# One group's convolution moved beside the chunk loop, and its first taps from GpSimd to ScalarE

**Trace summary.** One profiled execution on the slowest core, in us unless ns is written; L12 is line 12 of the kernel. 1 busy time (PEld: TensorE's weight loads), 2 busy tenths in 40 slices (PEclk: granted clock), 3 DMA queues, 4 the chain that ended last, 5 costly groups with the idle time before them and its releaser, 6 DMA issues.

```text
span 209.0 us, 3749 instructions
## 1 busy us (share of the span) xinstructions
PE 162.4 (78%) x907; PEld 121.3 (58%) x907; DVE 142.2 (68%) x454; ACT 120.8 (58%) x334; POOL 137.1 (66%) x215
## 2 busy tenths in 40 slices
PE   0179972197538999599999999999999769699930
PEld 0146631053223666466877778777878558699820
DVE  2695799999954458288897888898987631544400
ACT  2047595428655469878878778778776342334310
POOL 2371689885968525375779798888976743036883
PEclk9999997559755579999999999999999988999996
DMA  5800050100611241612433525256040100503342
GB/s 140 271 2 0 28 149 0 50 3 9 188 50 50 84 155 45 178 40 69 158 119 108 166 70 174 76 184 180 18 121 22 36 8 21 160 3 30 35 38 25
DMA packets 19615, 17.04 MB, mean 82 GB/s; under 512 B 4062, under 2 KB 14444, under 8 KB 19601
## 3 DMA queue, kind: packets, MB, share of 16 engines
q1 hardware_dynamic: 17648, 15.56, 24.9%
q0 software_dynamic: 1952, 1.32, 4.7%
HBM read 12.24 MB, written 4.50 MB: 80 GB/s over the span
## 4 chain that ended last, share of the span: by engine, by line
POOL 27%; DVE 21%; PE 21%; issue 19%; DMA 5%; POOLq 2%; ACT 1%; SPq 1%; DVEq 0%; ACTq 0%
DVE late L1206 6%; POOL slots_dram L534 4%; DVE acc L1206 4%; PE bank L1112 4%; POOL xdt L493 3%; POOL xw L486 3%; POOL dxs L494 3%; POOL rs L514 3%; POOL rms L503 3%; PE bank L1126 3%; DMA x_all<-in_x 2%; POOL msq L498 2%; PE bank L864 2%; POOL out_rows L586 2%; PE bank L855 2%
## 5 line engine op out<-in xcount | busy, mean ns | idle before, releaser
L586 POOL DMA_INDIRECT out_rows<-raw,tok x10 | 15.6, 1556 | 9.6 <-ACT raw L821 6.8
L680 ACT ACTIVATE late<-csb,ncs_all 128x128 f32<-128x128 f32 x64 | 20.3, 400 | 0.0
L737 ACT ACTIVATE late<-bank,par 128x256 f32<-128x256 f32 x28 | 12.7, 473 | 12.0 <-PE bank L995 12.0
L534 POOL DMA_INDIRECT slots_dram<-rowS,sloti x14 | 14.6, 1041 | 5.9 <-issue 5.9
L688 ACT ACTIVATE y_off<-bank,ex_all 128x64 f32<-128x64 f32 x64 | 14.7, 317 | 5.7 <-PE bank L941 5.6
L885 PE MATMUL bank<-ident,cv 128*128 128x128 f32 x32 | 8.7, 361 | 12.0 <-ACT cv L628 7.5
L949 PE MATMUL bank<-xdt,m_t 128*128 128x64 f32 x128 | 17.3, 281 | 0.6 <-issue 0.6
L949 PEld LDWEIGHTS bank<-xdt,m_t 128*128 128x128 f32 x128 | 16.3, 200 | 1.7 <-issue 1.5
L498 POOL TENSOR_TENSOR msq<-ssq,eps_sum 128x1 f32<-128x1 f32 x16 | 5.0, 310 | 17.8 <-ACT junk L700 17.8
L995 PE MATMUL bank<-xfT,wo 128*128 128x256 f32 x56 | 15.4, 397 | 0.1
L1320 DVE SCALAR_TENSOR_TENSOR state<-state,ex_all,bank 64x64 f32<-64x64 f32 x64 | 13.5, 267 | 2.8 <-PE bank L941 2.8
(11 more groups left out here) (176 smaller groups left out, 480.3 us busy)
## 6 DMA issues: line engine op xcount, KB each, us to landing
csb<-cs_dram SPq DMA_DIRECT2D x16, 256.0 KB, 3.5
w1s<-in_w SPq DMA_DIRECT2D x8, 256.0 KB, 3.6
w2s<-in_w SPq DMA_DIRECT2D x8, 256.0 KB, 4.0
x_all<-in_x SPq DMA_DIRECT2D x4, 256.0 KB, 5.0
bc_dram<-cv SPq DMA_DIRECT2D x4, 256.0 KB, 2.4
bcT<-bc_dram SPq DMA_DIRECT2D x16, 64.0 KB, 2.6
out_rows<-outrow SPq DMA_DIRECT2D x7, 128.0 KB
slots_dram<-fill SPq DMA_DIRECT2D x1, 645.0 KB, 5.5
```

The source lines that it names most:

```text
L534: pool.indirect_dma_start(slots_dram, bass.IndirectOffsetOnAxis(ap=sloti[:, j:j + 1], axis=0), rowS[:, j, :], None, bounds_check=SLOTS - 1 ...
L586: pool.indirect_dma_start(out, bass.IndirectOffsetOnAxis(ap=tok[:, t:t + 1], axis=0), yrow[:, t, :], None, bounds_check=T - 1, oob_is_err= ...
L680: last = act.activation(decay[:, k, h * P:(h + 1) * P], csb[:, k, h * P:(h + 1) * P], ACT.Exp, bias=ncs_all[:, bass.ds(c * H + h, 1)])
```

**Timings so far.**

- median of 3 runs (lowest, highest): 214.27 us (211.29, 214.48)
- the profiled execution's own time: 211.06 us
- its span in the profile: 209.0 us
- PE busy: 162.4 us (78%)
- DVE busy: 142.2 us (68%)
- POOL busy: 137.1 us (66%)
- ACT busy: 120.8 us (58%)
- TensorE clock granted, 35 to 50, 50 to 65 and 65 to 80 us: 0.57, 0.66, 0.66
- TensorE clock granted, 80 to 160 us: 1.00
- DVE busy, 35 to 50 us: 14.72 of 15 us

**Task.**

```python
xn = layernorm(x) * ln_w + ln_b
zxbcdt = xn @ in_proj_w.T                      # z 256, xBC 384, dt 4 columns
xBC = silu(conv_causal_4_taps(xBC) + conv_b)   # each channel by itself
xs, Bm, Cm = split(xBC)                        # 256, 64, 64
dt = softplus(dt + dt_bias); A = -exp(A_log)
y = ssd(xs * dt, dt * A, Bm, Cm) + D_skip * xs # a scan over the sequence
yg = rmsnorm(y * silu(z)) * norm_w
x = x + layernorm(x) + yg @ out_proj_w.T       # both residuals
x = x + ffn(layernorm(x))                      # top-1 of 8 experts, at most 160 rows each;
                                               # the other rows go through a shared layer
```

**Modification.** The last group's convolution leaves the part before the loop: its projection and ScalarE's reads stand in pair 0, its taps in pairs 0 and 1, its silu, gate and transposes at the end of pair 1; VectorE copies the result before pair 2. GpSimd's taps are gone: ScalarE makes the first tap of every block straight into the accumulator, and VectorE adds three taps for each, nine a group. The steps of the series follow one another with a single tap between them. The z projections and gates of groups 1 and 2 move ahead of the loop, and GpSimd's additions to x (`add_ln`) of groups 1 to 3 move beside the pairs. Not shown are new bank numbers, the buffer for the gathered rows, which no longer shares memory with the first taps, and the earlier load of chunks 0 and 1.

```diff
 SLOT_PARTS = ((0, 2), (2, 6), (6, ST))
-TAPS_V = (3, 3, 2)
+TAPS_V = (3, 3, 3)
 TAP_COUNT = (0, 3, 6)
...
 EPS = 1e-5
-LATE_Z = ((1,), (2, 3))
+ACC_OF = (0, 1, 0, 0)
 FAR = 1 << 20
...
-            return (4 if g == 0 else 5) + p
+            return (4 if g < G - 1 else 5) + p
+
+        def xbc_bank(g, m):
+            return (1 if g < G - 1 else 5) + m
+
+        def turn_bank(g, j):
+            return 6 + j % 2 if g < G - 1 else 7 - j % 2
...
+            sp_q.wait_ge(bc_stored, 16 * (G - 1))
+            sp_q.wait_ge(xs_ready, NT - GT)
+            pair(1)
+            store_bc(G - 1)
             sp_q.wait_ge(bc_stored, 16 * G)
             sp_q.wait_ge(xs_ready, NT)
-            for i in range(1, 3):
-                pair(i)
+            pair(2)
             with sp_q.Fori(3, PAIRS - 2) as i:
...
-            def first_taps(g):
-
-                m = NB - 1
-                pool.wait_ge(raw_ready, g * NB + m + 1)
-                if g:
-
-                    pool.wait_ge(tap_done, (g - 1) * SC + TAP_COUNT[m] + 1)
-                pool.tensor_tensor(tap0[:, m, :], raw[:, m, g * GW:(g + 1) * GW], col(C_CONVW + m * TAPS).to_broadcast([P, GW]),
-                                   ALU.mult).then_inc(tap0_step, 1)
-                pool.tensor_tensor(tap1[:, :], raw[:, m, g * GW + 1:(g + 1) * GW + 1], col(C_CONVW + m * TAPS + 1).to_broadcast([P, GW]),
-                                   ALU.mult).then_inc(tap0_step, 1)
-                pool.wait_ge(tap0_step, 2 * g + 2)
-                pool.tensor_tensor(tap0[:, m, :], tap0[:, m, :], tap1[:, :], ALU.add).then_inc(tap01_ready, 1)
-
...
-            pool.wait_ge(par_in, 16)
-            first_taps(0)
+            for g in range(G):
+                ln1_factor(0, g)
             pool.memset(fill[:, :, :], 0.0).then_inc(const0, 1)
...
-            add_ln(G - 1)
+            add_ln(1)
             pair(0)
-
+            add_ln(2)
+            pool.wait_ge(xs_ready, NT - GT)
+            pair(1)
+            add_ln(3)
             pool.wait_ge(xs_ready, NT)
-            for i in range(1, 3):
-                pair(i)
+            pair(2)
             with pool.Fori(3, PAIRS - 1) as i:
...
                 act.wait_ge(raw_ready, g * NB + m + 1)
-                if g:
-
-                    act.wait_ge(tap_done, (g - 1) * SC + TAP_COUNT[m] + 1)
-                act.activation(tap0[:, m, :], raw[:, m, g * GW:(g + 1) * GW], ACT.Copy, scale=col(C_CONVW + m * TAPS)).then_inc(tap0_ready, 1)
+                if g >= 2:
+
+                    act.wait_ge(cv_ready, (g - 2) * NB + m + 1)
+                act.activation(acc[ACC_OF[g]][:, m, :], raw[:, m, g * GW:(g + 1) * GW], ACT.Copy, scale=col(C_CONVW + m * TAPS)).then_inc(tap0_ready, 1)
...
             take_xnT(0)
+            take_channel(0, 0)
+            take_raw(0, 1)
             take_xnT(1)
-            take_raw(0, 0)
+            first_tap(0, 1)
+            take_channel(0, 2)
             take_xnT(2)
-            first_tap(0, 0)
-            take_raw(0, 1)
+            take_channel(1, 0)
             take_xnT(3)
-            first_tap(0, 1)
-            take_raw(0, 2)
-            take_channels(1)
+            take_channel(1, 1)
+            take_channel(1, 2)
             act.wait_ge(sp_step, 2)
...
             gate(0)
-            take_channels(2)
+            take_channel(2, 0)
             take_xs(0)
+            take_channel(2, 1)
+            take_channel(2, 2)
             silu_conv(1)
-            take_raw(3, 0)
-            first_tap(3, 0)
-            take_raw(3, 1)
-            first_tap(3, 1)
-            take_raw(3, 2)
             act.wait_ge(cs_turned, 1)
             act.activation(csT[:, :], bank[0][0:NT * H, 0:P], ACT.Copy).then_inc(csT_ready, 1)
+            gate(1)
             take_xs(1)
             silu_conv(2)
-            take_xs(2)
-            silu_conv(3)
+            gate(2)
             act.activation(ex_all[:, :, :].rearrange("p a n -> p (a n)"), sums[:, :, :].rearrange("p a n -> p (a n)"), ACT.Exp).then_inc(sums_exp, 1)
...
                     chunk_decay(2 * i + 2, 0, i + 1)
-                if isinstance(i, int) and i < 2:
-                    for g in LATE_Z[i]:
-                        gate(g)
+                if isinstance(i, int) and i == 0:
+                    take_channel(G - 1, 0)
+                    take_channel(G - 1, 1)
...
                     hidden(i - 2, 3)
+                if isinstance(i, int) and i == 0:
+                    take_channel(G - 1, 2)
                 if not last:
...
                     chunk_decay(2 * i + 3, 1, i + 1)
+                if isinstance(i, int) and i == 1:
+                    silu_conv(G - 1)
+                    gate(G - 1)
                 if begun(i):
...
                     pe.wait_ge(raw_ready, (g - 1) * NB + m + 1)
-                pe.matmul(bank[1 + m][:, :], win[:, DI + m * P:DI + (m + 1) * P], xnT[:, g * GW:(g + 1) * GW], start=True, stop=True).then_inc(xbc_done, 1)
+                if g == G - 1:
+
+                    pe.wait_ge(z_read, 2 * g)
+                    pe.wait_ge(xs_ready, GT * g)
+                pe.matmul(bank[xbc_bank(g, m)][:, :], win[:, DI + m * P:DI + (m + 1) * P], xnT[:, g * GW:(g + 1) * GW], start=True, stop=True).then_inc(xbc_done, 1)
...
                 for p in range(2):
-                    if g >= 2:
-
+                    if g == G - 1:
+                        pe.wait_ge(raw_ready, g * NB + p + 1)
+                    elif g:
                         pe.wait_ge(z_read, (g - 1) * 2 + p + 1)
...
                         pe.wait_ge(xs_ready, t - 1)
-                    to = bank[6 + j % 2]
+                    to = bank[turn_bank(g, j)]
                     for m in range(2):
...
             turn_xn(0)
+            xbc_proj(0, 0)
+            xbc_proj(0, 1)
             turn_xn(1)
-            xbc_proj(0, 0)
+            xbc_proj(0, 2)
             turn_xn(2)
-            xbc_proj(0, 1)
+            xbc_proj(1, 0)
             turn_xn(3)
-            xbc_proj(0, 2)
+            xbc_proj(1, 1)
+            xbc_proj(1, 2)
             for g in range(G):
                 dt_proj(g)
-            for m in range(NB):
-                xbc_proj(1, m)
             z_proj(0)
...
             pe.matmul(bank[0][:, 2 * w:3 * w], ones[:, :], a_all[:, :], start=True, stop=True).then_inc(sums_done, 1)
-            for m in range(NB):
-                xbc_proj(3, m)
+            z_proj(1)
             pe.wait_ge(cs_ready, 1)
...
             turn_cv(1)
+            z_proj(2)
             turn_cv(2)
-            turn_cv(3)
             pe.wait_ge(consts, 15)
...
                 diag(2 * i, 0)
-                if isinstance(i, int) and i < 2:
-                    for g in LATE_Z[i]:
-                        z_proj(g)
+                if isinstance(i, int) and i == 0:
+                    xbc_proj(G - 1, 0)
+                    xbc_proj(G - 1, 1)
+                if isinstance(i, int) and i == 1:
+                    z_proj(G - 1)
+                if isinstance(i, int) and i == 2:
+
+                    pe.wait_ge(xs_ready, NT)
                 if begun(i - 1):
...
                     hidden(i - 2, 3)
+                if isinstance(i, int) and i == 0:
+                    xbc_proj(G - 1, 2)
                 project(2 * i, 0)
+                if isinstance(i, int) and i == 1:
+
+                    pe.wait_ge(z_read, 2 * G)
+                    turn_cv(G - 1)
                 if begun(i - 1):
...
-                first = TAPS - TAPS_V[m]
-                if k == first:
-
-                    if m < NB - 1:
-                        dve.wait_ge(tap0_ready, g * (NB - 1) + m + 1)
-                    else:
-                        dve.wait_ge(tap01_ready, g + 1)
-                    if g >= 2:
-
-                        dve.wait_ge(cv_ready, (g - 2) * NB + m + 1)
+                if k == 1:
+
+                    dve.wait_ge(tap0_ready, g * NB + m + 1)
                 else:
-                    dve.wait_ge(tap_done, g * SC + TAP_COUNT[m] + k - first)
-                to = acc[g % 2][:, m, :]
-                before = tap0[:, m, :] if k == first else to
-                dve.scalar_tensor_tensor(out=to, in0=raw[:, m, g * GW + k:(g + 1) * GW + k], scalar=col(C_CONVW + m * TAPS + k), in1=before,
+                    dve.wait_ge(tap_done, g * SC + TAP_COUNT[m] + k - 1)
+                to = acc[ACC_OF[g]][:, m, :]
+                dve.scalar_tensor_tensor(out=to, in0=raw[:, m, g * GW + k:(g + 1) * GW + k], scalar=col(C_CONVW + m * TAPS + k), in1=to,
                                          op0=ALU.mult, op1=ALU.add).then_inc(tap_done, 1)
-            dve.wait_ge(par_in, 16)
             stats(0)
+            normalise(0)
             stats(1)
-            normalise(0)
             stats(2)
...
-            for k in range(1, TAPS):
-                tap(0, 0, k)
-            tap(0, 1, 1)
+            dve.wait_ge(par_in, 16)
+            for m in range(NB):
+                for k in range(1, TAPS):
+                    tap(0, m, k)
```

(135 more changed lines are left out.)

**Effect.** New time over old: 0.9944, so faster.

| | before | after |
|---|---|---|
| median of 20 runs | 213.01 us | 210.30 us |
| lowest, highest | 209.69, 216.23 us | 207.90, 212.80 us |
| profiled execution, its own time | 211.06 us | 210.23 us |
| its span | 209.0 us | 208.3 us |

The ratio after to before is 0.9944, with a 95% interval of 0.9918 to 0.9970. The kernel became faster by about half a per cent; a gain of about 11 us had been forecast. (Executions over 1.5% above the fastest of their kernel are left out of every ratio in this document, which is why this one is nearer to 1 than the two medians are.)

What follows compares the result with a forecast made beforehand. The prediction took the chain of waits through VectorE to bound the 64 us before chunk 0. Winning 13 to 16 us there, less 2 to 5 us, gave about 11 us below 214.27 us: 202.5 us, between 196 and 209.

Steps and rivals of the forecast that it cites:

- The forecast's own sum: Whole kernel: 13 to 16 us won before the loop, less 2 to 5 us, about 11 us below 214.27 us.
- The first part: Ahead of the loop: shorter VectorE work starts chunk 0 at 48 to 51 us, 13 to 16 us earlier.
- The net loss in pairs 0 and 1: Pairs 0 and 1: added taps, reads and the convolution's end, less relief from z projections, give back 2 to 5 us.
- the late z projections: Beside the loop: they shrink from three groups to one, which offsets part of the loss in pairs 0 and 1.
- a wait of 2.13 us: The wait for the gate, 2.13 us before the change, claimed to shrink with the late z projections.
- From pair 3 on nothing changes: Loop from pair 3 on: no gain or loss was claimed there.
- The way to the other side: Pair 1: convolution's end stalls every engine over 10 us, VectorE's taps in the pairs take 1.5 us; ends at 216 us.

**Why the prediction was wrong.**

The forecast was 202.5 us, faster by over 2%; measured were 210.3 us, a ratio of 0.9944. (The forecast's own sum, 11 us less than 214.27 us, is 203.3 us; the 0.8 us between the two decide nothing here.)

**The main cause.** The shorter first part gave the loop over pairs of chunks a lead of 16.7 us at chunk 0 (its first matmul starts at 47.39 us instead of 64.13 us) and 19.2 us at chunk 4, and two things took it back between chunks 4 and 7. TensorE waited for the end of the last group's convolution, so that chunk 4 to chunk 5 took 13.8 us instead of 3.3 us: 10.5 us lost. In that wait TensorE was idle for 6.70 us and its granted clock fell from 0.98 to 0.50, where it stayed until about 102 us; chunk 5 to chunk 7 took 20.0 us instead of 12.25 us: 7.8 us lost. That leaves a lead of 1.0 us at chunk 7 (103.51 instead of 104.50 us), and the profiled spans differ by 0.7 us. With seven throwaway matmuls in that wait, and nothing else changed, the clock stayed at 1.00, chunk 5 to chunk 7 took 11.75 us, and the kernel took 202.67 us (ratio to before 0.9618). So the half clock was shown to hide about 7 us of the gain: 6.9 us by the ratios, (0.9944 - 0.9618) x 213, with 4 to 10 us possible by their intervals. That this kernel came within 0.2 us of the forecast is luck and does not make the forecast's sum right, as the next points show. In the forecast's own terms, measured by the lead: 13 to 16 us won ahead of the loop were 16.7 us; 2 to 5 us given back beside the loop were 7.9 us (the lead at chunk 5 was 8.8 us); nothing behind that was 7.8 us.

**The first part: right in its mechanism, a little too small.** The prediction had the series of short steps for dt done at 30 us, the last tap of the convolution before the loop at 43.5 us and chunk 0 at 48 to 51 us. The trace has 28.72, 41.72 and 47.39 us; from the last tap to chunk 0 it is 5.7 us, where 4.4 us had been carried over. The taps behind the series cost 0.75 us each as assumed, and GpSimd did nothing from 24 to 42 us. Before, the same instruction took 0.74 us with only a small operation of GpSimd beside it (at 42.03 us), 1.53 us beside a tap of GpSimd (at 49.97 us) and 1.41 us beside GpSimd's addition to x (at 58.34 us), which the prediction had put down to its taps too. The Trainium skill, "GPSIMD Engine Reference", section "Specifications", says that GpSimd shares its SBUF interfaces with VectorE and contends with VectorE instructions that have two SBUF inputs; the tap is one, and these rows agree with that. Not every operation of GpSimd costs so much: the first nine taps after the change took 0.76 us each (6.81 / 9) beside its small operations on 128x4 numbers and its memsets.

**The net loss in pairs 0 and 1: the step that failed first.** The prediction put at 2 to 5 us what the group moved beside the loop would give back, reckoning from the last tap: silu, gate, transposes and copies, 5 to 8 us, less what the late z projections and a wait of 2.13 us would no longer cost. It was 7.9 us from chunk 0 to chunk 5. The relief came: by chunk 4 the lead had grown by 2.5 us. The chain was sized well too (from 78.14 us, the end of the taps, to 84.23 us, the end of the copies, is 6.1 us). But TensorE's wait does not begin at the last tap. It begins when TensorE reaches the transposes in its own order, at 73.28 us, while VectorE still had chunk 3's sums and three taps to do: 4.9 of the 6.70 us lie before the last tap's end. The transposes added 3.5 us at half clock, and the next chunk's front (its first matmuls) stood behind both. Moving the transposes behind that front, in TensorE's order alone, brought it from 83.50 to 74.11 us and the time to 205.71 us (ratio to before 0.9799), although the clock fell there too. The front after that came only 4.0 us earlier (89.21 instead of 93.25 us): the transposes still stood ahead of it and could start no sooner (80.02 instead of 79.98 us), so what was won is the work that TensorE did ahead of them.

**"From pair 3 on nothing changes": the step that failed second.** Pair 2 had no term either. The prediction left out what the wait does to the work behind it, 7.8 us from chunk 5 to chunk 7. Behind an idle TensorE the matmuls of pairs 2 and 3 took up to 1.8 times as long: the first one of a front (two passes) took 0.79 us at 93.25 us, and 0.49 us at 103.51 us, when the clock was back; four small ones (eight passes of 128x128 by 128x64) took 1.80 us at 96.65 us, and 1.00 us at 71.58 us, before the wait. From chunk 7 to chunk 15 the two kernels do run in step (46.31 us before, 46.15 us after). The Trainium skill, "TensorE: Matmul & The Clock Gate", section "HAM oscillation — how this bites in real kernels", tells of the same effect: an engine that waits is throttled again, and its next burst starts cold. The trace agrees with it (0.98 to 0.50).

**The way to the other side.** The prediction named a stall of every engine for over 10 us at the convolution's end, together with taps at 1.5 us in the pairs. The stall came in part: chunk 4 to chunk 5 took 10.5 us longer, with TensorE idle for 6.70 us, ScalarE for 6.40 us, GpSimd for 4.16 us and VectorE for 2.60 us in one piece. The taps did not slow down so far: three took 2.31 to 2.89 us, 0.77 to 0.96 us each. The half clock stood in their place.

**What stays open.** With the last group's convolution put back ahead of the loop the kernel took 209.05 us (ratio to before 0.9824), and with ten throwaway matmuls there as well 208.23 us (0.9823). In the latter the half clock came back at other places, from 64 to 75 us and around 90 us, so these runs do not say what the place of the convolution would be worth at a full clock. What the wait costs by itself was not measured either: with the throwaway matmuls in it, chunk 4 to chunk 5 still took 12.6 us. In the kernel's text VectorE makes the last group's copies ahead of pair 2, and GpSimd waits there for all sixteen chunks' copies, though its first operation then is for chunk 6, which is of the second group; placing copies and wait later was not tried.

**What to carry to other kernels.**

When a change makes one engine finish earlier, look in each engine's own order for the first instruction that then waits, and count the wait from where that engine arrives, not from the last step of the chain that it waits for. Moving the waiting instruction behind other work wins only what of that work fits into the wait (here the next front came 9.4 us earlier, the one after it 4.0 us). Read the granted clock of the stretches behind a new TensorE wait: if work there is bound by TensorE, a wait can cost as much again behind it as in it. A few matmuls without use, put into the wait, are a cheap way to tell the two apart, and here they were worth about 7 us. They are no remedy for every place: ten of them ahead of the loop, with the convolution put back there, left the ratio where it was (0.9823 and 0.9824).

**What the runs showed of the hardware.**

The clock did not come back at once when work returned: from 80 to about 102 us TensorE was busy without a pause at 0.50. It also fell in a stretch with only short idle pieces: with the transposes moved later, the clock was 0.50 from 76 to 78 us, where TensorE was busy throughout, after a stretch from 72 to 74 us in which it was busy for 0.68 us in all. In the kernel before, TensorE was idle for 2.13 us up to 86.56 us, and the clock was 1.00 from 85 to 90 us. The idle time just ahead of a stretch is therefore no sure sign of the clock in it; the granted clock of the stretch itself has to be read.
